# Weight quantisation in 512-column halves with alternating buffers, and the two weights interleaved

**Profile.** How to read it: one execution, slowest core, us unless ns; L and a number is a source line. 1 busy time by engine, 2 the same in 40 slices (tenths; PEclk the granted TensorE clock), 3 DMA queues, 4 the chain that set the end, 5 groups by cost and what they waited for, 6 DMA issues and landing times. The chain is left out here.

```text
span 5975.3 us, 50203 instructions; the slowest of 8 cores (5923.6 to 5975.3 us)
## 1 busy us (share of the span) xinstructions
PE 3213.7 (54%) x12182; PEld 1096.6 (18%) x12354; DVE 1879.0 (31%) x3008; ACT 1956.5 (33%) x2337; POOL 160.2 (3%) x134
## 2 busy tenths in 40 slices
PE   0464555555665644545556640000287878878786
PEld 0120101011001211010010000000143434434343
DVE  2224333333333343333333334566411010110101
ACT  0005362653661052626627620222211111111111
POOL 0000000000000000000000000000000000000000
PEclk9875555555556856565565555555688889888788
DMA  3210101001001101010010015222101000000000
GB/s 81 73 44 15 46 10 45 8 7 44 6 6 48 53 12 47 9 46 7 8 44 6 6 59 178 79 63 63 46 15 29 15 29 15 15 29 15 29 15 15
DMA packets 82157, 205.86 MB, mean 34 GB/s; under 512 B 15799, under 2 KB 16056, under 8 KB 81884
## 3 DMA queue, kind: packets, MB, share of 16 engines
q1 hardware_dynamic: 72604, 169.08, 9.6%
q0 software_dynamic: 9280, 33.56, 1.4%
HBM read 168.79 MB, written 33.82 MB: 34 GB/s over the span
## 5 line engine op out<-in xcount | busy, mean ns | idle before, releaser
L497 ACT ACTIVATE a_tE<-psA 128x1024 f32<-128x1024 f32 x640 | 655.8, 1025 | 807.3 <-PE psA L489 783.0
L505 DVE TENSOR_TENSOR a_p<-a_ph 128x1024 bf16<-128x1024 bf16 x640 | 443.1, 692 | 1215.4 <-ACT a_ph L502 1098.5
L502 ACT ACTIVATE a_ph<-a_tE 128x1024 bf16<-128x1024 f32 x640 | 676.1, 1056 | 61.9 <-ACT a_tE L497 2.8
L489 PE MATMUL psA<-a_Q,a_K 64*128 64x512 bf16 x1280 | 652.0, 612 | 9.3 <-DVE a_Q L455 9.3
L533 PE MATMUL psU<-a_p,a_V 128*65 128x512 bf16 x640 | 330.8, 620 | 485.0 <-DVE a_p L505 269.5
L533 PE MATMUL psO<-a_p,a_V 128*65 128x512 bf16 x640 | 330.5, 619 | 469.6 <-DVE a_p L505 264.5
L917 PE MATMUL psA<-b_Wp,b_h 128*128 128x512 bf16 x1920 | 519.9, 392 | 23.1 <-issue 23.1
L941 DVE TENSOR_SCALAR b_u<-psU 16x256 bf16<-16x256 f32 x16 | 6.6, 412 | 1263.0 <-PE psU L925 1263.0
L905 PE MATMUL psA<-g_bprow,g_onesb 1*128 1x512 bf16 x64 | 29.8, 616 | 679.2 <-ACT b_h L889 679.2
L873 PE MATMUL psO<-b_X1T,b_Wfc 128*128 128x256 bf16 x2048 | 293.7, 291 | 78.7 <-ACT b_Wfc L762 66.0
L387 PE MATMUL psA<-a_xT,a_wqkv 128*128 128x512 bf16 x503 | 136.0, 438 | 337.9 <-DVE a_xT L291 337.1
(11 more groups left out here) (91 smaller groups left out, 2864.8 us busy)
## 6 DMA issues: line engine op xcount, KB each, us to landing
g_wstg<-xT SPq DMA_DIRECT2D x128, 256.0 KB
b_ws<-wfcT SPq DMA_DIRECT2D x64, 512.0 KB
b_ws<-wpF SPq DMA_DIRECT2D x64, 512.0 KB
a_xf<-x SPq DMA_DIRECT2D x32, 512.0 KB
g_bc<-recb SPq DMA_DIRECT2D x128, 128.0 KB
x1scr<-g_xo POOLq DMA_DIRECT2D x32, 512.0 KB, 5.0
b_x1f<-x1scr SPq DMA_DIRECT2D x32, 512.0 KB
out<-g_xo POOLq DMA_DIRECT2D x32, 512.0 KB, 4.7
```

The costliest lines, as they stand in the source:

```text
L489: kb.op("tensor", lambda E, r2=r2, kc=kc, pb=pb, kchunk=kchunk, pp=pp: E.matmul(psA[:, (2 * pp + r2) * 512:(2 * pp + r2 + 1) * 512], a_K[p ...
L497: ve = kb.op("scalar", lambda E, pp=pp: E.activation(a_tE[:, :], psA[:, pp * 1024:(pp + 1) * 1024], AF.Exp, scale=0.125), waits=[(sPE, sco ...
L502: vl = kb.op("scalar", lambda E: E.activation(a_ph[:, :], a_tE[:, :], AF.Ln, bias=1.0), waits=[(sDV, st.get("ph_sq", 0))], inc=sAC)
L505: vsq = kb.op("vector", lambda E, pp=pp: E.tensor_tensor(a_p2[:, pp * 1024:(pp + 1) * 1024], a_ph[:, :], a_ph[:, :], ALU.mult), waits=[(sA ...
```

**Starting point.**

- time, median of 3: 5952.72 us (5942.64 to 5956.03)
- time of the profiled execution: 5976.99 us
- its span, slowest core (core 2): 5975.3 us
- spans of cores 0 to 3: 5969.2, 5970.8, 5975.3, 5974.0 us
- spans of cores 4 to 7: 5932.9, 5950.9, 5923.6, 5947.8 us
- mean granted TensorE clock: 0.659 to 0.666
- busy, TensorE matmul: 3213.7 us (54%)
- busy, VectorE: 1879.0 us (31%)
- busy, ScalarE: 1956.5 us (33%)
- DMA: 205.86 MB, mean 34 GB/s
- `b_d` scaling (L743), 64 times: first starts at 3758.0 us, last at 4281.8 us

**Reference program.**

```python
def fake_quant_weight(w, bits=8):
    qmax = 2.0 ** (bits - 1) - 1
    scale = jnp.max(jnp.abs(w)) / qmax
    wq = jnp.clip(jnp.round(w / scale), -qmax - 1, qmax) * scale
    return w + jax.lax.stop_gradient(wq - w)

def qat_lora_linear(x, W, b, A, B):
    Wq = fake_quant_weight(W)
    return einsum('bsi,oi->bso', x, Wq) + b + 2 * ((x @ A.T) @ B.T)

x = layernorm(x + attn(x, w_qkv, w_proj, b_proj))        # x: (16, 2048, 1024)
h = gelu(qat_lora_linear(x, W_fc, b_fc, A_fc, B_fc))     # W_fc: (4096, 1024)
h = qat_lora_linear(h, W_proj, b_proj, A_proj, B_proj)   # W_proj: (1024, 4096)
x = layernorm(x + h)
```

**Modification.** Each piece of 128x1024 of the second pass is handled as two halves of 512 columns: two loads of 256 KB, and each of the seven operations twice, on 512 columns. `b_ws` is used as four slots of 512 columns instead of two of 1024. Halves use the left and the right 512 columns of `b_d`, `b_zi` and `b_r` in turn, each with its own wait for the buffer to be free. The pieces of W_proj no longer come after all of W_fc: after each quarter of W_fc (16 halves) come 8 halves of W_proj, after the last quarter the remaining 40. The gates of the matmuls are set accordingly.

```diff
--- before.py
+++ after.py
@@ -724,63 +724,81 @@
                 out=g_scl[:, :], in_=d_scr8.broadcast_to([128, 8])),
                 waits=[vb1])
 
-            ws_free2 = [(sDV, ws_free[0]), (sDV, ws_free[1])]
-            qst = {"d_free": 0, "rfin": 0, "qi": 0, "first": True}
+            ws_free2 = [(sDV, ws_free[0]), (sDV, ws_free[0]),
+                        (sDV, ws_free[1]), (sDV, ws_free[1])]
+            qst = {"d_free": [0, 0], "rfin": [0, 0], "qi": 0, "first": True}
             qfc_gate = [0, 0, 0, 0]
             wp_gate = [0] * FC
-
-            def emit_p2_step(which, src, dst, n):
+            QN = 512
+
+            def emit_p2_half(which, src, dst):
                 sc = 4 * which
-                slot = qst["qi"] % 2
+                wslot = qst["qi"] % 4
+                p = qst["qi"] % 2
+                z0 = p * QN
                 qst["qi"] += 1
-                vd = kb.dma("sync", lambda E, src=src, slot=slot, n=n: E.dma_start(
-                    out=b_ws[:, slot * 1024: slot * 1024 + n], in_=src),
-                    waits=[ws_free2[slot]])
-                wq = [vd, (sDV, qst["d_free"])]
+                vd = kb.dma("sync", lambda E, src=src, wslot=wslot: E.dma_start(
+                    out=b_ws[:, wslot * QN: (wslot + 1) * QN], in_=src),
+                    waits=[ws_free2[wslot]])
+                wq = [vd, (sDV, qst["d_free"][p])]
                 if qst["first"]:
                     wq.append(scl_ready)
                     qst["first"] = False
-                vz = kb.op("scalar", lambda E, slot=slot, n=n, sc=sc: E.activation(
-                    b_d[:, 0:n], b_ws[:, slot * 1024: slot * 1024 + n],
+                vz = kb.op("scalar", lambda E, wslot=wslot, z0=z0, sc=sc: E.activation(
+                    b_d[:, z0:z0 + QN], b_ws[:, wslot * QN:(wslot + 1) * QN],
                     AF.Identity, scale=g_scl[:, sc + 1:sc + 2]),
                     waits=wq, inc=sAC)
-                ws_free2[slot] = (sAC, vz)
-                kb.op("vector", lambda E, n=n: E.tensor_copy(
-                    b_zi[:, 0:n], b_d[:, 0:n]), waits=[(sAC, vz)])
-                kb.op("vector", lambda E, n=n: E.tensor_copy(
-                    b_r[:, 0:n], b_zi[:, 0:n]),
-                    waits=[(sAC, qst["rfin"])])
-                kb.op("vector", lambda E, n=n: E.tensor_tensor(
-                    b_d[:, 0:n], b_d[:, 0:n], b_r[:, 0:n], ALU.subtract))
-                kb.op("vector", lambda E, n=n: E.scalar_tensor_tensor(
-                    b_r[:, 0:n], b_d[:, 0:n], 0.5, b_r[:, 0:n],
-                    ALU.is_ge, ALU.add))
-                vstt2 = kb.op("vector", lambda E, n=n: E.scalar_tensor_tensor(
-                    b_r[:, 0:n], b_d[:, 0:n], -0.5, b_r[:, 0:n],
-                    ALU.is_ge, ALU.add), inc=sDV)
-                qst["d_free"] = vstt2
-                vfin = kb.op("scalar", lambda E, dst=dst, n=n, sc=sc: E.activation(
-                    dst, b_r[:, 0:n], AF.Identity,
+                ws_free2[wslot] = (sAC, vz)
+                kb.op("vector", lambda E, z0=z0: E.tensor_copy(
+                    b_zi[:, z0:z0 + QN], b_d[:, z0:z0 + QN]),
+                    waits=[(sAC, vz)])
+                kb.op("vector", lambda E, z0=z0: E.tensor_copy(
+                    b_r[:, z0:z0 + QN], b_zi[:, z0:z0 + QN]),
+                    waits=[(sAC, qst["rfin"][p])])
+                kb.op("vector", lambda E, z0=z0: E.tensor_tensor(
+                    b_d[:, z0:z0 + QN], b_d[:, z0:z0 + QN],
+                    b_r[:, z0:z0 + QN], ALU.subtract))
+                kb.op("vector", lambda E, z0=z0: E.scalar_tensor_tensor(
+                    b_r[:, z0:z0 + QN], b_d[:, z0:z0 + QN], 0.5,
+                    b_r[:, z0:z0 + QN], ALU.is_ge, ALU.add))
+                vstt2 = kb.op("vector", lambda E, z0=z0: E.scalar_tensor_tensor(
+                    b_r[:, z0:z0 + QN], b_d[:, z0:z0 + QN], -0.5,
+                    b_r[:, z0:z0 + QN], ALU.is_ge, ALU.add), inc=sDV)
+                qst["d_free"][p] = vstt2
+                vfin = kb.op("scalar", lambda E, dst=dst, z0=z0, sc=sc: E.activation(
+                    dst, b_r[:, z0:z0 + QN], AF.Identity,
                     scale=g_scl[:, sc + 2:sc + 3],
                     bias=g_scl[:, sc + 3:sc + 4]),
                     waits=[(sDV, vstt2)], inc=sAC)
-                qst["rfin"] = vfin
+                qst["rfin"][p] = vfin
                 return vfin
 
-            def emit_p2_wfc():
-                steps = w_steps(0)
-                for i, (src, dst, n) in enumerate(steps):
-                    vfin = emit_p2_step(0, src, dst, n)
-                    if i % CC == CC - 1:
-                        qfc_gate[i // CC] = vfin
-
-            wp_steps_list = list(enumerate(w_steps(1)))
-
-            def pump_wp(k):
-                while k > 0 and wp_steps_list:
-                    f, (src, dst, n) = wp_steps_list.pop(0)
-                    wp_gate[f] = emit_p2_step(1, src, dst, n)
-                    k -= 1
+            def halves(steps):
+                out = []
+                for (src, dst, n) in steps:
+                    out.append((src[:, 0:QN], dst[:, 0:QN]))
+                    out.append((src[:, QN:n], dst[:, QN:n]))
+                return out
+
+            wfc_halves = halves(w_steps(0))
+            wp_halves = halves(w_steps(1))
+
+            def emit_p2_all():
+                fi = 0
+                pi = 0
+                for hh in range(4):
+                    for _ in range(16):
+                        vfin = emit_p2_half(0, *wfc_halves[fi])
+                        fi += 1
+                    qfc_gate[hh] = vfin
+                    nwp = 8 if hh < 3 else 40
+                    for _ in range(nwp):
+                        if pi >= 64:
+                            break
+                        vfin = emit_p2_half(1, *wp_halves[pi])
+                        pi += 1
+                        if pi % 2 == 0:
+                            wp_gate[pi // 2 - 1] = vfin
 
             stB = {
                 "x1f_free": [attn_done["dv"]] * 4,
@@ -855,8 +873,7 @@
 
             tiles = [(s, it) for s in range(SEQ) for it in range(8)]
             pro = tile_prologue(*tiles[0])
-            emit_p2_wfc()
-            pump_wp(FC)
+            emit_p2_all()
             for tix, (s, it) in enumerate(tiles):
                 if True:
                     u_ready, tp, rows0 = pro
```

**Outcome.** The edit cost 2.3% of the run time.

| | before | after |
|---|---|---|
| time, median of 10 runs | 5952.19 us | 6096.87 us |
| ratio, 95% interval | | 1.0228 [1.0205, 1.0251] |
| profiled execution, span of the slowest core | 5975.3 us (core 2) | 6072.6 us (core 3) |
| second pass, first scaling to first GELU, that core | 3758.0 to 4290.1: 532.1 us | 3708.3 to 4387.3: 679.0 us |
| from the first GELU to the end, that core | 1685.2 us | 1685.3 us |

The kernel became 2.3% slower. As a length, 0.0228 × 5952 = 136 us (interval 122 to 149 us). The medians lie 145 us apart because they contain slow executions (6045.42 us before; 6161.09 and 6163.24 us after, at a lower granted clock on one half of the chip), which the ratio leaves out. The second pass grew by about 147 us on every core: 531.6 to 532.3 us became 678.1 to 679.5 us.

The account below looks back on a forecast made before the run. The prediction took the serial ScalarE-VectorE quantisation chain, which TensorE waits behind, as the bound: a pair of halves 10.60 us against 8.28 for a piece, 148 us more over 64 pairs, so 6100 us, range 6078 to 6124.

Parts of the forecast that it names:

- The chain would stay serial: Quantisation stage between attention and the feed-forward tiles: nothing new overlaps, the same chain is walked 128 times instead of 64.
- The price of a half: Quantisation stage: 0.72 + 2 × 0.43 + 3 × 0.69 + 0.81 + 0.84 = 5.30 us; a pair 10.60 against 8.28.
- the bold term: Quantisation stage: gaps and handovers of 0.84 us in a half, the same as in a whole piece.
- Loads stay hidden: Quantisation stage: loads are issued up to four halves ahead and ScalarE never waited for one, so they add no time.
- The order of the two weights does not matter: Quantisation stage: interleaving W_fc and W_proj changes nothing, since the first GELU is behind all of it either way.
- The tiles keep their time: Feed-forward tiles after quantisation: left alone by the change; the TensorE clock there may shift by some us.
- The total, 6100 us: Whole kernel: 64 pairs cost 148 us more, giving 6100 us, range 6078 to 6124; slower was given 0.95.
- The way to be faster that was named: Quantisation stage: ScalarE scales the next half during VectorE's work; pair 6.9 us, kernel about 5862 us; faster given 0.03.

**Why the prediction was right.**

The main cause, stated outright: the change doubled the number of instructions and handovers on a serial chain that nothing covers, and left the chain serial. Each pair of halves takes 10.58 us where one piece took 8.28, and 64 times 2.30 us is the 147 us by which the weight quantisation stage (the second pass) grew, from 532 to 679 us. The kernel became 2.3% slower.

- **The chain would stay serial, because ScalarE queues the write of one half ahead of the scaling of the next.** Right. With only these two exchanged on ScalarE, the same halves took 444 us instead of 679 and the kernel 5838.87 us. With both halves forced into one buffer region, so that the alternation is gone, the stage took 681 to 682 us: the second region had brought next to nothing.
- **The price of a half, from rows of the kernel before: 5.30 us.** Right to 0.01 us; measured 5.29. (The prediction has 7.44 us busy and 0.84 us of gaps in a piece; its rows add up to 7.45 and 0.83.) The casts were put at 427 ns and measured 427, the three corrections at 692 and measured 692, the scaling at 719 and measured 721, the write at 812 and measured 814. The gaps and handovers were taken as 0.84 us for a half as for a whole piece, and measured 0.83. That was the bold term, and it makes up 52.5 of the 147 us. It held because the gaps do not depend on the width: 0.10 us between two VectorE operations, 0.09 us between ScalarE's two, 0.15 to 0.17 us at each handover, for whole pieces and halves alike. That the sizes came out within 2 ns is in part luck: they were taken from other operations, a VectorE addition with an operand in PSUM, the memory that TensorE writes to (692 ns), and two ScalarE ones that differ in partitions and type (the 428 ns saved; measured 426).
- The page "ScalarE: Activation LUTs" of the Trainium skill, section "What ACT_TABLE_LOAD costs", gives 186 ns plus 0.833 ns for each column, and 93 ns for each pointer operand. By it, as an estimate, the scaling (one pointer) would take 1132 and 706 ns and the write (two) 1225 and 799 ns at 1024 and 512 columns. The traces show 1147, 721, 1240 and 814: the same slope and the same 93 ns between the two, 15 ns above it each time.
- **Loads stay hidden.** Right. No wait of the stage names a load, and with the order on ScalarE exchanged even a half every 3.45 us on all 8 cores was fed in time.
- **The order of the two weights does not matter.** Right. Whole pieces in the new order gave a ratio of 1.0002 [0.9971, 1.0034] and a stage of 532 us; halves in the old order a stage of 679 us.
- **The tiles keep their time.** Right: 1685.2 and 1685.3 us at a granted clock of 0.86 on the slowest cores, and 1684 to 1686 us on 14 of the 16 cores of the two profiled executions. The other two, cores 0 and 1 of the kernel before, had a clock of 0.84 there and took 1711 and 1713 us.
- **The total, 6100 us.** Measured 6096.87, within the range. The stage alone says +147, the whole kernel +136 [122, 149], which agree within the interval. A difference of about 11 us was in a place that the prediction did not look at: the first pass over the weights, whose program is unchanged, took 186 us on average over the cores of the kernel before and 175 after. That holds beyond these two: each of the four kernels with halves walked it in 167 to 178 us and each of the three with whole pieces in 177 to 188 us, one profiled execution each. On the slowest cores VectorE's waits there for loads of `b_ws` came to 94.3 us before and 82.5 us after. Why the same loads came faster is open, and no run here tests it. The start of the second pass also varied with attention, from 3694 to 3758 us over the cores of the two executions, so that the 11 us between the two lengths are not shown to be these.
- **The way to be faster that was named** (ScalarE scaling ahead, 6.9 us for a pair, 5862 us) did not happen in this kernel, but its mechanism is real: with the exchanged order a pair took 6.90 us, the stage 444 us, 88 us less than before, and the kernel 5838.87 us. That is 23 us below the 5862; the stage is where the prediction put it, and the rest lies outside it.

How the 147 us divide follows from the two kernels in which ScalarE's scaling was queued ahead of the write, one with halves and one with whole pieces. Once VectorE waits for nobody, ScalarE's work and the handovers are hidden, and halves still cost 84 us more than whole pieces (444 against 360 us). So about 84 us of the cost sits on VectorE: 51 us of busy time from ten shorter operations in place of five, and some 33 us of gaps (five more of 0.10 us, 64 times, are 32 us). The other 63 us are ScalarE's two instructions (44 us) and the doubled handovers between the engines.

**What to carry to other kernels.**

Splitting the work and alternating buffers overlaps nothing while one engine's queue holds the last step of piece i ahead of the first step of piece i+1. Look in the timeline for two engines whose idle times are each other's work, and exchange the queue order first; with whole pieces, a doubled buffer and that order, this kernel went from about 5957 us to 5775.69 us. Price a split from rows before making it: for each instruction, twice the duration at half the width minus the duration at full width, plus one more gap or handover, times the count. On a serial chain all of it counts; once the engines overlap, only the share of the busiest engine does (84 of 147 us here).

**What the runs showed of the hardware.**

- The cost that does not shrink with the width, as twice the half minus the whole: 159 ns for VectorE's float32 operations, 160 ns for its casts, 295 ns for ScalarE's scaling with one pointer operand and 388 ns for its write with two. The page "VectorE: DVE Perf Modes" of the Trainium skill, section "The TRN2 errata — SBUF-src ops pay a fixed extra latency per instruction", gives (N + 151) / 0.96 ns for a float32 addition of two tensors, 691 ns for 512 columns; the traces agree, with 692 ns for the subtraction here.
- Between two VectorE operations in a row lie about 0.10 us that belong to neither (0.69 us long, 0.80 us from start to start), at 512 and at 1024 columns alike. They are as much part of a split's price as the busy time.
- ScalarE's write and VectorE's operations did not slow each other when they overlapped: 814 and 692 ns in the serial kernel, 814 and 692 to 693 ns in the overlapped one.
